# A causal mask inside the row maximum of an attention, in place of a matrix product

**Profile.** The page is one execution under the profiler, slowest core; times in us unless marked ns, Lnnn a source line. Parts: engine busy times, 40 slices in busy tenths (PEclk is TensorE's granted clock), DMA queues, the critical chain, the costliest instruction groups (busy, mean ns, idle before and its releaser), DMA issues. The chain is left out here.

```text
span 957.3 us, 16603 instructions
## 1 busy us (share of the span) xinstructions
PE 867.5 (91%) x5403; PEld 733.9 (77%) x5406; DVE 714.8 (75%) x1182; ACT 572.9 (60%) x1379; POOL 515.7 (54%) x405
## 2 busy tenths in 40 slices
PE   3899999999996787999999999999999855999697
PEld 2788988898896565788888888888888743777586
DVE  5768777786878896888888888888888845667823
ACT  3676767757663465576777777777777542555321
POOL 2676667656656003476666666666676536543400
PEclk9999999999997999999999999999999966999799
DMA  9110011011000001010000101010100002000001
GB/s 302 60 45 4 40 44 44 0 44 44 12 1 1 0 1 55 1 56 1 25 31 0 55 0 55 0 55 0 55 0 12 1 0 97 1 0 2 0 1 45
DMA packets 9206, 28.45 MB, mean 30 GB/s; under 512 B 1585, under 2 KB 6257, under 8 KB 6865
## 3 DMA queue, kind: packets, MB, share of 16 engines
q1 hardware_dynamic: 9168, 27.98, 8.4%
HBM read 26.93 MB, written 1.05 MB: 29 GB/s over the span
## 5 line engine op out<-in xcount | busy, mean ns | idle before, releaser
L155 PE MATMUL bank<-xT_hi,a_w_hi 128*128 128x512 f32 x256 | 112.5, 440 | 3.4 <-DVE xT_lo L146 3.4
L155 PE MATMUL bank<-xT_lo,a_w_hi 128*128 128x512 f32 x256 | 102.5, 401 | 0.0
L155 PE MATMUL bank<-xT_hi,a_w_lo 128*128 128x512 f32 x256 | 102.5, 401 | 0.0
L1144 POOL TENSOR_TENSOR a_swapped<-a_swapped,rope 128x512 f32<-128x512 f32 x64 | 88.0, 1396 | 10.5 <-ACT a_swapped L1217 10.5
L155 PE MATMUL bank<-a_w_hi,xT_hi 128*128 128x256 f32 (+1 forms) x256 | 91.9, 359 | 1.7 <-DVE a_qT L1338 1.1
L404 POOL TENSOR_TENSOR a_swapped<-a_swapped,rope 128x512 f32<-128x512 f32 x32 | 49.0, 1532 | 76.1 <-ACT a_swapped L507 76.1
L155 PE MATMUL bank<-a_w_lo,xT_hi 128*128 128x256 f32 (+1 forms) x256 | 86.4, 337 | 0.0
L155 PE MATMUL bank<-a_w_hi,xT_lo 128*128 128x256 f32 (+1 forms) x256 | 86.4, 337 | 0.0
L1125 POOL TENSOR_TENSOR a_w_lo<-a_w_raw,a_w_hi 128x512 fp32r<-128x512 f32 (+1 forms) x30 | 48.0, 1602 | 30.8 <-ACT a_w_hi L1210 30.8
L116 POOL TENSOR_TENSOR ln_rstd<-ln_var_eps,ln_power 128x4 f32<-128x4 f32 x12 | 13.2, 1106 | 88.9 <-DVE ln_var_eps L110 79.5
L155 PEld LDWEIGHTS bank<-xT_hi,a_w_hi 128*128 128x128 f32 x256 | 49.3, 193 | 14.8 <-DVE a_qT L1338 4.4
(11 more groups left out here) (237 smaller groups left out, 2875.8 us busy)
## 6 DMA issues: line engine op xcount, KB each, us to landing
a_w_raw<-in_w SPq DMA_DIRECT2D x8, 1280.0 KB, 5.5
a_w_raw<-in_w SPq DMA_DIRECT2D x8, 1024.0 KB, 4.8
x_ffn_w<-in_ffn_w SPq DMA_DIRECT2D x2, 1024.0 KB, 10.3
x<-in_x SPq DMA_DIRECT2D x1, 1024.0 KB, 5.7
ctx<-in_ctx SPq DMA_DIRECT2D x1, 1024.0 KB, 17.5
out<-x SPq DMA_DIRECT2D x1, 1024.0 KB, 4.5
f_gate_int<-in_ffn_gate SPq DMA_DIRECT2D x1, 704.0 KB, 4.2
f_up_int<-in_ffn_up SPq DMA_DIRECT2D x1, 704.0 KB, 5.6
```

Of the source, the lines that this page charges most:

```text
L155: last = pe.matmul(out, w, x, start=(kts[0] == 0 and i == 0), stop=(kts[-1] == KT - 1 and i == len(passes) - 1))
L1144: pool.tensor_tensor(sw, sw, rope1[:, 1:2, :].to_broadcast([128, HB, S]), ALU.mult).then_inc(sine_done, 1)
```

**Old kernel.**

| what | before |
|---|---|
| time, median of 3 runs | 962.76 us (957.75 to 964.05) |
| the profiled execution: its own time / its span | 959.09 us / 957.3 us |
| mean granted TensorE clock (share of full speed) | 0.962 |
| TensorE products, busy | 867.5 us (91%), 5403 |
| VectorE, busy | 714.8 us (75%), 1182 |
| ScalarE, busy | 572.9 us (60%), 1379 |
| GpSimd, busy | 515.7 us (54%), 405 |
| 35 to 285 us (most of the first attention): TensorE / VectorE / ScalarE / GpSimd | 245.25 / 192.01 / 164.54 / 162.01 us of 250 |

**Computes.**

```python
scores = g * sem_scores + (1.0 - g) * geo_scores     # 16 heads, 128 queries x 128 keys, 8 batches
causal = jnp.tril(jnp.ones((sl, sl), dtype=bool))
scores = jnp.where(causal[None, None], scores, NEG_INF)
attn = jax.nn.softmax(scores, axis=-1)
out = jnp.einsum('bhqk,bhkd->bhqd', attn, v).reshape(b, sl, H * DV)
return out @ wo
```

**Change tried.** The mask product is dropped, and each of the four score products of a head opens and closes its own quarter of the bank. VectorE does four operations a head in place of one: each adds the mask to 128 columns of scores, multiplies by -1, writes the result back in place and takes the minimum of the row, which is the negated row maximum. The exponentials read the negated scores with a scale of -1. A memset of one column stands ahead of the four operations.

```diff
+            opened = [sb(f"opened{e}", [128, 1]) for e in range(2)]
...
-                                last = act.activation(probs[e][:, b, :], SC[e][:, b * 128:(b + 1) * 128], ACT.Exp,
+                                last = act.activation(probs[e][:, b, :], SC[e][:, b * 128:(b + 1) * 128], ACT.Exp, scale=-1.0,
                                                       bias=nmax[e][:, b:b + 1], accum_out=rsum[e][:, b:b + 1])
...
                             hold(dve, exped, p, 2, c - 2, e)
-                            dve.tensor_reduce(nmax[e][:, :], SC[e][:, :].rearrange("p (b t) -> p b t", b=HB),
-                                              AX.X, ALU.max, negate=True).then_inc(maxed, 1)
+                            dve.memset(opened[e][:, :], 0.0)
+                            for b in range(HB):
+                                own = SC[e][:, b * 128:(b + 1) * 128]
+                                last = dve.tensor_tensor_reduce(own, own, mask_f[:, :], -1.0, 3.0e38, ALU.add, ALU.min, nmax[e][:, b:b + 1])
+                            last.then_inc(maxed, 1)
...
-                                pe.matmul(SC[e][:, cols], qk[h][e][0][:, cols], qk[h][e][1][:, cols],
-                                          start=(b == 0), stop=False)
-
-                            pe.matmul(SC[e][:, :], ident_h[:, :], mask_h[:, :].unsqueeze(1).to_broadcast([128, HB, 128]),
-                                      start=False, stop=True).then_inc(scored, 1)
+                                last = pe.matmul(SC[e][:, cols], qk[h][e][0][:, cols], qk[h][e][1][:, cols], start=True, stop=True)
+                            last.then_inc(scored, 1)
```

**Effect.** The edit hardly moved the run time (+0.45%).

| what | before | after |
|---|---|---|
| time, median of 20 runs each | 959.47 us (957.03 to 964.05) | 963.73 us (962.09 to 966.16) |
| the profiled execution: its own time / its span | 959.09 / 957.3 us | 964.68 / 962.9 us |
| TensorE products, busy | 867.5 us, 5403 | 865.8 us, 5371 |
| VectorE, busy | 714.8 us, 1182 | 734.3 us, 1438 |

The ratio is 1.0045, 95% interval 1.0034 to 1.0056: the kernel became 4.3 us slower. TensorE has 32 products fewer, VectorE 256 instructions more and 19.5 us more work.

A forecast was written before the change was run, and what follows sets the result against it. TensorE was taken to set the pace in the first attention. A reciprocal 0.72 us later, less about 0.1 us of room, over 16 steps made some 10 us: 973 us, 8 times in 10 between 962 and 986 us.

The forecast's parts named there:

- The path and its thin margin: First attention, head 0's scores through row maximum, exponentials, reciprocal and normalization to transposes: only 0.16 us of room in a step.
- The price of a head's row maximum: VectorE, first attention: four operations and a memset replace one 0.69 us reduction; 1.2 to 1.9 us a head, likeliest 1.6.
- What holds the reciprocal: VectorE, head 0: both row maxima and head 0's exponentials end at 204.15 us, so the reciprocal comes 0.72 us later.
- The gain of the mask product on the path: TensorE, first attention: of two mask products dropped a step, 0.22 us each, only the first shortens the path.
- One kind of step for all 16: First attention: the delay read in one step, 0.72 us less about 0.1 us of room, was taken for all 16 steps.
- The sum: Whole kernel: 0.72 us less about 0.1 us of room, over 16 steps, some 10 us slower, giving 973 us.
- The way to the other side: VectorE's four operations overlap, a head takes about 0.9 us, only the mask product's time comes off: about 961 us.

**Why the kernel became slower, and what the prediction had right and wrong.**

The main cause: in the changed kernel head 0's row maximum takes 1.17 us instead of 0.69 us, and it lies on the path scores, row maximum, exponentials, reciprocal, normalization, transposes, which had next to no room. TensorE, which has less to do, waits at its end: 8.7 us in 15 places between 40 and 285 us, where it was 0.6 us. Three comparisons show it. With the change in head 0 alone the kernel took 964.61 us against 959.49 us, the whole loss. With the change in head 1 alone, which gives VectorE as much more to do, it took 958.01 us. With the results in SBUF and each quarter releasing its own exponential it took 954.28 us, where the same VectorE operations with the exponentials waiting for all four took 962.22 us.

**The path and its thin margin** (the prediction took the transposes to stand right behind the products ahead of them, with 0.16 us of room): right in the step that it read. There the reciprocal came 0.41 us later and the transposes 0.30 us, so the 0.1 us of room that it subtracted was there. The removed products then can't help much, as was said: with them left out and nothing in their place the kernel took 957.16 us against 958.36 us, a ratio of 0.9984 whose interval holds 1, though TensorE saved about 7 us.

**The price of a head's row maximum** (1.2 to 1.9 us, likeliest 1.6 us): this is the step that failed. The first head's maximum is through after 1.17 us, just below the range, and both heads after 2.17 us instead of 3.2 us. An operation lasts 327 ns and its read-out 143 ns, about what was assumed for each, but they don't add up: in the trace of the changed kernel one operation starts 0.25 us behind the other. The prediction took durations where the difference between starts was wanted, though it had used such differences for TensorE. The Trainium skill's page "VectorE: DVE Perf Modes", section "Two Vector instructions with no wait between them", says that an operation that also writes out its accumulator is two instructions, the second without inputs; the trace agrees, with 128 operations and 128 read-outs. The same page's section "The DRAIN you can't avoid" says that the next operation does not start until the pipeline is empty, unless it is one of those that are not held and start earlier; here the starts are 0.25 us apart at 0.33 us of duration, so this case is of the second sort.

**What holds the reciprocal** (the second row maximum and head 0's exponentials, both ready at the same time): only the exponentials do. The second maximum is through at 205.10 us, and the reciprocal starts at 205.68 us, 0.57 us after VectorE fell idle. It comes 0.41 us later in the step than before, not 0.72 us.

**The gain of the mask product on the path** (0.22 us a step, since head 0's scores are ready that much sooner): mis-sized too, and the other way. In the step that the prediction read, the maximum starts only 0.08 us sooner. The scores there wait for VectorE's last rotation, which takes 1.80 us instead of 0.69 us and now starts just behind a GpSimd operation, not just ahead of it. The kernels that lost time have this late rotation; the one with the change in head 1 alone has not. That it follows from the late reciprocal is read from the order of the rows; no run separates its share of the loss.

**One kind of step for all 16** (the margin was read in one step and multiplied): the steps are of two kinds. In every second one GpSimd's normalization already stood behind a weight split in the kernel before, started 4.12 us behind the scores and kept TensorE waiting for some 0.28 us. Here the reciprocal comes 0.30 us later and the normalization only 0.18 us, and an earlier reciprocal gains nothing.

**The sum** (10 us, from 962.76 us to 973 us): 4.3 us were measured, and the base of the comparison was 959.47 us, 3.3 us below the three runs that the prediction started from. With 1.17 us for a head the prediction's own sum gives a reciprocal 0.26 us late, less 0.1 us of room, and 2.6 us over 16 steps (its 0.3 us a step at 1.2 us a head leaves the room out). So the price was too high, the gain on the path too high as well, and the two errors partly cancel; that the time of 963.73 us lies in the range of 962 to 986 us is partly luck. Of the 9.3 us between forecast and measurement the base makes 3.3 us. The forecast of slower was right, and more than twice too much.

**The way to the other side** (operations overlap so far that a head takes 0.9 us and the kernel gets to 961 us): the operations do overlap, and one head follows the other after 0.97 us. But the path needs the last read-out of head 0, and that comes after 1.17 us.

**What to carry to other kernels.**

Before work is moved off the busiest engine, ask what that engine waits for next: work put on a path that ends at it costs its latency beyond the room of that path, once a step, while what is taken off is spent waiting. Price a run of short operations by the difference between their starts, and look at two or three steps of a loop before multiplying one, since another engine's list may hold every second step. When one operation becomes several, let each release its own successor: here that alone, with the results in SBUF, was worth 7.9 us and turned a loss into a gain of 0.6% over the kernel before.

**What the runs showed of the hardware.**

Where the result goes matters for the four operations. With the result in PSUM they started 0.25 us apart and the read-out took 143 ns; with the result in SBUF they started 0.21 us apart, and the read-out took 83 ns in the mean. ScalarE's exponentials pay part of it back: reading from PSUM they started 0.34 us apart, from SBUF 0.39 us. The Trainium skill's page "VectorE: DVE Perf Modes", section "The TRN2 errata — SBUF-src ops pay a fixed extra latency per instruction", gives ScalarE a larger fixed cost from SBUF than from PSUM; these runs agree, with 0.05 us.

In these runs, which of two operations on VectorE and GpSimd starts first goes with which of them is slow. VectorE's addition of 64 x 512 took 0.69 us where it started 0.04 to 0.10 us ahead of a GpSimd subtraction of 128 x 512, which then took some 1.75 us; where it started 0.03 to 0.05 us behind, it took 1.8 us and GpSimd's 1.28 us. Some 0.1 us of shift lies between the two.

The stage behind shows part of the loss in the profiled execution. The last step's copies on ScalarE (ctxT) start at 295.7 us before and 299.2 us after, 3.5 us apart, while the spans differ by 5.6 us. In between, TensorE has little to do in both kernels and its granted clock falls in both: first before, then after (busy time and count of TensorE, weight loads, VectorE, ScalarE, GpSimd, then the granted clock, DMA share and GB/s).

```profile
292.00:296.00 4.00, 1.76 (x14) 1.41 (x12) 3.90 (x12) 2.99 (x6) 2.78 (x2) 1.00 0.00 0
296.00:300.00 4.00, 1.54 (x7) 1.54 (x8) 3.45 (x2) 3.29 (x6) 4.00 (x3) 0.57 0.00 0
300.00:304.00 4.00, 3.76 (x19) 3.55 (x18) 3.58 (x3) 0.00 (x0) 4.00 (x4) 0.58 0.00 0
```

```profile
298.00:302.00 4.00, 0.09 (x1) 0.09 (x1) 3.93 (x3) 3.93 (x7) 4.00 (x3) 1.00 0.00 0
302.00:306.00 4.00, 4.00 (x21) 4.00 (x22) 3.07 (x3) 0.74 (x2) 4.00 (x3) 0.57 0.02 4
...
310.00:314.00 4.00, 4.00 (x10) 3.11 (x10) 2.83 (x14) 1.17 (x2) 1.01 (x1) 0.50 0.00 0
```

A clock of 0.57 is mostly the 1.2 GHz level, 0.50 is that level throughout. The fall is not new, but it reaches further into the cross attention. These are the windows of its first 64 products, before and after:

```profile
306.20:321.90 15.70, 15.70 (x64) 13.03 (x64) 11.81 (x35) 4.78 (x8) 2.02 (x2) 0.89 0.01 1
```

```profile
309.60:326.70 17.10, 17.05 (x64) 13.99 (x64) 11.82 (x35) 4.78 (x8) 2.02 (x2) 0.82 0.00 0
```

The same 64 products take 17.05 us instead of 15.70 us, with a granted clock of 0.82 instead of 0.89 of 2.4 GHz; time and clock multiply to 14.0 us in both, so the clock accounts for the difference. How much of the median's 4.3 us comes from this is open, since it was read in one execution of each kernel. It is hardly most of it: eleven of the 20 executions of the changed kernel were granted 0.962 over the whole, as the profiled one of before, and their median is 962.95 us, still 3.5 us above 959.47 us.
